# New keys of four kv heads in one transpose, softmax division behind attention, V gathered by half sequences

**Profiler page.** How to read it: one execution, slowest core, us unless ns; L and a number is a source line. 1 busy time by engine, 2 the same in 40 slices (tenths; PEclk the granted TensorE clock), 3 DMA queues, 4 the chain that set the end, 5 groups by cost and what they waited for, 6 DMA issues and landing times.

```text
span 1349.0 us, 27955 instructions
## 1 busy us (share of the span) xinstructions
PE 1234.5 (92%) x8104; PEld 1077.2 (80%) x8104; DVE 964.5 (71%) x2000; ACT 835.3 (62%) x1758; POOL 685.6 (51%) x661
## 2 busy tenths in 40 slices
PE   2889998899999999989999999999898989699998
PEld 0567786688779999989898998989898988588873
DVE  6367886688518988989898988889898952233362
ACT  2156687688638777777777777777777752222310
POOL 0246788788404666767576766667576720000000
PEclk9889999999999999999999999999999999799999
DMA  8999658754443868686877878677868764655101
GB/s 344 412 341 324 247 174 253 251 172 147 138 136 112 278 223 281 228 281 222 283 239 252 270 237 278 218 264 237 290 202 279 250 193 164 194 146 154 34 1 62
DMA packets 205693, 297.13 MB, mean 220 GB/s; under 512 B 17444, under 2 KB 165284, under 8 KB 197540
## 3 DMA queue, kind: packets, MB, share of 16 engines
q1 hardware_dynamic: 186306, 228.27, 50.9%
q0 software_dynamic: 18432, 67.12, 14.4%
q10 hardware_dynamic: 866, 0.79, 0.2%
HBM read 249.98 MB, written 46.14 MB: 220 GB/s over the span
## 4 chain that ended last, share of the span: by engine, by line
PE 36%; POOL 26%; issue 20%; DMA 5%; SPq 4%; DVE 4%; ACT 3%; POOLq 1%; DVEq 0%; ACTq 0%
PE proj_ps L811 15%; POOL probs L586 14%; PE acc L923 10%; POOL vt L540 9%; DMA vt<-vcache,v_now 3%; PE acc L960 2%; PE l_ps L799 2%; PE o_ps L895 2%; PE turn_ps L821 2%; POOL v_now L535 1%; PE s_ps L871 1%; SPq L360 1%; SPq L517 1%; DMA o_raw<-o_scratch 1%; PE pt_ps L881 1%
## 5 line engine op out<-in xcount | busy, mean ns | idle before, releaser
L586 POOL TENSOR_TENSOR probs<-probs,inverse 128x544 f32<-128x544 f32 x256 | 280.5, 1096 | 269.2 <-DVE inverse L1141 264.3
L895 PE MATMUL o_ps<-probs_t,vt 128*128 128x128 f32 x2560 | 333.2, 278 | 44.3 <-DMA vt<-vcache,v_now 43.5
L895 PEld LDWEIGHTS o_ps<-probs_t,vt 128*128 128x128 f32 x2560 | 308.9, 193 | 51.0 <-issue 25.6
L1122 DVE TENSOR_TENSOR k_lo<-kt,k_hi 128x544 fp32r<-128x544 f32 x256 | 339.5, 1326 | 1.5 <-ACT k_hi L690 1.5
L733 ACT ACTIVATE probs_t<-pt_ps 128x640 f32<-128x640 f32 x256 | 180.4, 705 | 162.3 <-PE pt_ps L881 162.1
L741 ACT ACTIVATE probs<-probs,low 128x544 f32<-128x544 f32 x256 | 189.5, 740 | 0.3 <-DVE low L1144 0.3
L1144 DVE CUSTOM_DVE_ANT_0 probs<-s_ps,mask 128x544 f32<-128x544 f32 x256 | 180.8, 706 | 9.1 <-PE s_ps L871 9.1
L881 PE MATMUL pt_ps<-const,probs 128*128 128x128 f32 x1280 | 183.8, 275 | 0.1
L811 PE MATMUL proj_ps<-w_hi,x1t_hi 128*128 128x512 f32 x384 | 163.0, 425 | 13.4 <-DVE x1t_lo L1051 9.8
L540 POOL DMA_INDIRECT vt<-vcache,v_now x128 | 164.2, 1283 | 20.5 <-issue 7.8
L871 PE MATMUL s_ps<-k_hi,q_hi 128*128 128x288 f32 (+1 forms) x512 | 169.3, 331 | 3.5 <-DVE low L1144 3.1
(11 more groups left out here) (103 smaller groups left out, 2020.3 us busy)
## 6 DMA issues: line engine op xcount, KB each, us to landing
kt<-kcache SPq DMA_DIRECT2D x512, 128.0 KB, 4.2
w_sb<-w SPq DMA_DIRECT2D x33, 1024.0 KB, 10.9
w_raw<-wqkv SPq DMA_DIRECT2D x22, 1024.0 KB, 6.0
qk_scratch<-staged SPq DMA_DIRECT2D x80, 256.0 KB, 3.1
q_raw<-qk_scratch SPq DMA_DIRECT2D x32, 512.0 KB, 4.8
o_scratch<-o_sb SPq DMA_DIRECT2D x31, 512.0 KB, 4.5
o_raw<-o_scratch SPq DMA_DIRECT2D x7, 2048.0 KB, 12.0
wo_raw<-wo SPq DMA_DIRECT2D x8, 1024.0 KB, 5.1
```

Of the source, the lines that this page charges most:

```text
L586: pool.tensor_tensor(probs[:, r, 0:KEYS], probs[:, r, 0:KEYS], inverse[:, r:r + 1].to_broadcast([P, KEYS]), ALU.mult)\
L895: last = pe.matmul(o_ps[n % 2][:, 0:P], vt[:, c, j, hk * D:(hk + 1) * D], probs_t[:, n % 2, j * P:(j + 1) * P], start=(j == 0), stop=(j == ...
L1122: dve.tensor_tensor(k_lo[:, r].rearrange("d (a b) -> d a b", b=PSIZE), kt[:, c, :, hk * PSIZE:(hk + 1) * PSIZE], k_hi[:, r].bitcast(F32).r ...
```

**Starting point.**

| what | value |
|---|---|
| median of three runs | 1349.25 us (1340.32 to 1356.73) |
| the profiled execution | 1349.0 us span |
| busy share of the span | PE 92%, PEld 80%, DVE 71%, ACT 62%, POOL 51% |
| from 560 to 800 us (240 us of stage B) | PE 223.59, DVE 213.29, ACT 184.64, POOL 160.30 us busy; DMA share 0.75, 255 GB/s |
| from 1200 to 1250 us (50 us of stage C) | PE 50.00, DVE 17.11, ACT 14.55, POOL 0.00 us busy; DMA share 0.60, 166 GB/s |
| K pages, 128 KB each, issue to landing | 4.2 us |
| four heads of the attention's output, 2048 KB | 12.0 us |
| four heads of Wo, 1024 KB | 5.1 us |
| stage C, longest wait of ScalarE for loaded output | 17.0 us, once |

**Computes.**

```python
q, k, v = x @ Wq.T, x @ Wk.T, x @ Wv.T       # 32 query heads, 8 kv heads, D = 128
q, k = rope(rmsnorm(q, q_norm_w)), rope(rmsnorm(k, k_norm_w))
kc, vc = k_cache[block_table], v_cache[block_table]      # 16 pages of 32 keys: 512 cached keys
k_all, v_all = concat([kc, k]), concat([vc, v])          # 544 keys, the last 32 are the new ones
scores = einsum('bqhd,bkhd->bhqk', q, repeat(k_all, 4)) * SCALE    # masked by cache_seqlens
probs = softmax(scores)
o = einsum('bhqk,bkhd->bqhd', probs, repeat(v_all, 4))
x = x + o.reshape(32, 32, 4096) @ Wo.T
```

**Modification.**

- A pair's 512 cached keys take four transposes and four products with V. The 32 new keys of four kv heads are copied by GpSimd into one 128 x 128 tile, transposed once, copied once, and multiplied by four products that each use 32 rows of the array; each adds to its own PSUM bank. The four banks of output are copied by VectorE in one instruction per four pairs.
- The probabilities stay undivided. The row sums of all 256 pairs are kept, transposed and inverted once behind the attention, stored, and loaded in stage C as a broadcast over all partitions (2048 KB for each four heads); GpSimd multiplies the loaded output of each head with them, ahead of ScalarE's split.
- V is kept in four buffers of half a sequence (four kv heads), gathered in rows of 2 KB instead of 4 KB. The gathers of half k+3 are issued behind the copy of the new columns of half k.
- The new values are stored in four transfers per unit instead of one, and loaded for all 128 partitions. VectorE writes one spare column ahead of each row bound.

```diff
...
         kt = sb("kt", [P, 2, SLOTS, HK * PSIZE])
-        vt = sb("vt", [P, 2, NCH, HK * D])
+        vt = sb("vt", [P, UNITS_KEPT, NCH, PER * D])
+        vn = sb("vn", [P, 2, HALVES, D])
...
-        probs = sb("probs", [P, 4, NCH * P])
+        probs = sb("probs", [P, 2 * PER, KEYS])
...
         mask = sb("mask", [P, 2, KEYS])
         low = sb("low", [P, 4])
-        total = sb("total", [P, 4])
-        inverse = sb("inverse", [P, 4])
         probs_t = sb("probs_t", [P, 2, NCH * P])
+        new_t = sb("new_t", [P, 2, P])
...
+        total = sb("total", [P, HK * NB])
+        inverse = sb("inverse", [P, HK * NB])
         s_ps = stage_b.enter_context(nc.psum_tensor("s_ps", [P, 2 * HID], F32))
-        pt_ps = [stage_b.enter_context(nc.psum_tensor(f"pt_ps{i}", [P, 2 * HID], F32)) for i in range(2)]
-        o_ps = [stage_b.enter_context(nc.psum_tensor(f"o_ps{i}", [P, HID], F32)) for i in range(2)]
+        pt_ps = [stage_b.enter_context(nc.psum_tensor(f"pt_ps{i}", [P, HID], F32)) for i in range(2)]
+        o_ps = stage_b.enter_context(nc.psum_tensor("o_ps", [P, PER, HID], F32))
...
+        new_ps = o_ps[:, PER - 1, P:2 * P]
...
             def load_new_v(b, c):
-                sp.dma_start(vt[0:SEQ, c, NCH - 1], v_dram[bass.ds(b * SEQ, SEQ), :]).then_inc(s_vnew[c], 16)
+                sp.dma_start(vn[:, c], v_dram[bass.ds(b, 1)].rearrange("o f h s d -> (o h s) f d"))\
+                  .then_inc(s_vnew[c], 16)
...
                 sp.wait_ge(s_square, u + 1)
-                sp.dma_start(v_dram[t * P:(t + 1) * P, h * HID:(h + 1) * HID], square[:, c])\
-                  .then_inc(s_vstored[c], 16)
+                for b in range(TB):
+                    sp.dma_start(v_dram[TB * t + b, h].rearrange("h s d -> s h d"),
+                                 square[SEQ * b:SEQ * b + SEQ, c].rearrange("s (h d) -> s h d", d=D))\
+                      .then_inc(s_vstored[c], 16)
...
+            def load_inverse(k, c):
+                sp.dma_start(inv_b[c].rearrange("p b n -> p (b n)"),
+                             inv_dram[bass.ds(k, 1), :].partition_broadcast(P)).then_inc(s_oin[c], 16)
...
-            for ks in (slice(0, 1), slice(1, HK)):
-                sp.wait_ge(s_o, HK * (NB - 1) + ks.stop)
-                sp.dma_start(o_dram[NB - 1, :, ks.start * P:ks.stop * P],
-                             o_sb[:, 1, ks].rearrange("d k n -> d (k n)")).then_inc(s_ostored[1], 16)
-                if ks.start == 0:
+            sp.wait_ge(s_inv, 1)
+            for f in range(HALVES):
+                sp.dma_start(inv_dram.rearrange("k (b n) -> (k b) n", n=P)[f * P:(f + 1) * P],
+                             inverse[:, f * P:(f + 1) * P]).then_inc(s_invout, 16)
+            for f in range(HALVES):
+                sp.wait_ge(s_o, HALVES * (NB - 1) + f + 1)
+                heads = slice(f * PER, (f + 1) * PER)
+                sp.dma_start(o_dram[NB - 1, :, heads.start * P:heads.stop * P],
+                             o_sb[:, 1, heads].rearrange("d k n -> d (k n)")).then_inc(s_ostored[1], 16)
+                if f == 0:
+                    sp.wait_ge(s_invout, 16 * HALVES)
+                    load_inverse(0, 0)
                     for c in range(2):
                         sp.wait_ge(s_ostored[c], 16 * NB // 2)
                     load_heads(0, 0, slice(NB - 2, NB))
             sp.wait_ge(s_ostored[1], 16 * (NB // 2 + 1))
             load_wo(1, 1)
             load_heads(1, 1)
+            load_inverse(1, 1)
...
                     sp.wait_ge(s_olo, HEADS * (i - 1) + G * (c + 1))
                     load_wo(2 * i + c, c)
                     load_heads(2 * i + c, c)
+                    load_inverse(2 * i + c, c)
...
-            def gather(c, j):
-
-                pool.indirect_dma_start(vt[:, c, j], None, vcache,
-                                        bass.IndirectOffsetOnAxis(ap=v_now[:, c, j:j + 1], axis=0))\
-                    .then_inc(s_v[c], 16)
+            def gather(c, f, j):
+
+                k = c * HALVES + f
+                pool.indirect_dma_start(vt[:, k, j], None, vcache.rearrange("r (f n) -> (r f) n", f=HALVES),
+                                        bass.IndirectOffsetOnAxis(
+                                            ap=v_now[:, c, f * NCH + j:f * NCH + j + 1], axis=0))\
+                    .then_inc(s_v[k], 16)
...
+            def new_columns(t, x):
+                k, y, z = TP // PER * t + x, x + UNITS_KEPT - 1, x + UNITS_KEPT
+                mine = TP // PER * t + y
+                fetch = not isinstance(mine, int) or UNITS_KEPT <= mine < GROUPS
+                rows = z % HALVES == 0 and (not isinstance(mine, int) or mine + 1 < GROUPS)
+                if rows:
+                    for f in range(HALVES):
+                        pool.wait_ge(s_v[(z + f) % UNITS_KEPT], 16 * NCH * (2 * t + z // UNITS_KEPT))
+                if fetch:
+                    pool.wait_ge(s_rows, TB * t + y // HALVES + 1)
+                    pool.wait_ge(s_pv, PER * (mine - UNITS_KEPT + 1))
+                if after_start(k - 1):
+                    pool.wait_ge(s_nt, k - 1)
+                pool.wait_ge(s_exp, PER * (k + 1))
+                columns = probs[:, x % 2 * PER:x % 2 * PER + PER, L:KEYS]
+                pool.tensor_tensor(new_p[:, x % 2], columns, one[:, 0:1].unsqueeze(1).to_broadcast([P, PER, PSIZE]),
+                                   ALU.mult).then_inc(s_newp, 1)
+                if rows:
+                    rows_of(TB * t + z // HALVES, z // HALVES % 2)
+                if fetch:
+                    for j in range(NCH):
+                        gather(y // HALVES % 2, y % HALVES, j)
+
             def tile(t):
-                for n in range(TP):
-                    p, r = TP * t + n, n % 4
-                    m = n // HK + 1
...
+            def head(i, n):
+
+                c, g = n // G, n % G
+                if g == 0:
+                    pool.wait_ge(s_oin[c], 48 * (i + 1) + (16 if c == 0 else 0))
+                cols = slice(g * SEQ, (g + 1) * SEQ)
+                pool.tensor_tensor(o_raw[c][:, :, cols], o_raw[c][:, :, cols], inv_b[c][:, :, cols],
+                                   ALU.mult).then_inc(s_onorm, 1)
+
...
-                    act.activation(probs_t[:, n % 2], pt_ps[n % 2][:, 0:NCH * P], ACT.Copy)\
-                       .then_inc(s_ptc, 1)
+                    act.activation(probs_t[:, n % 2], pt_ps[n % 2][:, :], ACT.Copy).then_inc(s_ptc, 1)
+                    if n % PER == 1:
+                        k = TP // PER * t + (n - 2) // PER
+                        act.wait_ge(s_nt, k + 1)
+                        if after_start(k - 1):
+                            act.wait_ge(s_pvn, k - 1)
+                        act.activation(new_t[:, (n - 2) // PER % 2], new_ps, ACT.Copy).then_inc(s_ntc, 1)
...
-                    act.activation(probs[:, n % 4, 0:KEYS], probs[:, n % 4, 0:KEYS], ACT.Exp,
-                                   bias=low[:, n % 4:n % 4 + 1], scale=-1.0,
-                                   accum_out=total[:, n % 4:n % 4 + 1]).then_inc(s_exp, 1)
+                    mine = probs[:, n % (2 * PER)]
+                    act.activation(mine, mine, ACT.Exp, bias=low[:, n % 4:n % 4 + 1], scale=-1.0,
+                                   accum_out=total[:, bass.ds(n % HK * NB + TB * t + n // HK, 1)])\
+                       .then_inc(s_exp, 1)
...
                 c, g, h = n // G, n % G, HEADS * i + n
-                if g == 0:
-
-                    act.wait_ge(s_oin[c], 32 * (i + 1) + (16 if c == 0 else 0))
+                act.wait_ge(s_onorm, h + 1)
...
             def turn_probs(p, n):
-                pe.wait_ge(s_norm, p + 1)
+                pe.wait_ge(s_exp, p + 1)
...
-            def values(p, n, arrived):
-
-                hk, c = n % HK, n // HK % 2
-                if hk == 0:
-                    pe.wait_ge(s_v[c], 16 * (NCH - 1) * arrived)
-                    pe.wait_ge(s_vnew[c], 16 * arrived)
+            def turn_new(k, n):
+                pe.wait_ge(s_newp, k + 1)
+                if after_start(k):
+                    pe.wait_ge(s_o, k)
+                pe.transpose(new_ps, new_p[:, n % 2].rearrange("p h s -> p (h s)"), ident)\
+                  .then_inc(s_nt, 1)
+
+            def values(p, k, n, arrived):
+
+                f, h = n // PER % UNITS_KEPT, n % PER
+                if h == 0:
+                    pe.wait_ge(s_v[f], 16 * NCH * arrived)
+                    if after_start(k):
+                        pe.wait_ge(s_o, k)
+                if h == PER - 1:
+                    pe.wait_ge(s_ntc, k + 1)
                 pe.wait_ge(s_ptc, p + 1)
-                if after_start(p - 1):
-                    pe.wait_ge(s_o, p - 1)
                 for j in range(NCH):
-                    last = pe.matmul(o_ps[n % 2][:, 0:P], vt[:, c, j, hk * D:(hk + 1) * D],
-                                     probs_t[:, n % 2, j * P:(j + 1) * P],
-                                     start=(j == 0), stop=(j == NCH - 1))
```

(128 more changed lines are left out.)

51 lines of the change are left out of this document (13 added, 38 removed).

**Predicted.** The prediction took TensorE to bound the attention, with VectorE and DMA close behind; 1349 us less 100 saved there plus 28 added (25 in stage C, 3 for inversion and V stores) gave 1277 us, between 1232 and 1330.

**Outcome.** New time over old: 0.968, so faster.

The changed kernel takes 1303.07 us (median of four runs, 1300.01 to 1307.7) against 1347.19 us of the kernel before on the same chip: a ratio of 0.968, 95% interval 0.964 to 0.972. It is 44 us faster.

What follows compares the result with a forecast made beforehand.

Steps and rivals of the forecast that it cites:

- TensorE bounds a slot of 2.41 us, and V's late landing and the recovery behind it make it 2.73: Attention, kernel before: TensorE needs 2.41 us per pair between stalls; late V (27.8 us over 18 sequences) and recovery make 2.74.
- The slot falls to 2.20 to 2.35 us: Attention, TensorE's time per pair after the change: about 2.35 us if the small operations run one after another, 2.2 if overlapping.
- V's stall goes, because V is asked for eleven slots ahead: Attention: V is requested eleven slots before its use, so TensorE's stall for V should go.
- VectorE lands near 2.1 to 2.2 us a pair, DMA near 2.05: Attention, busy time per pair: VectorE falls from 2.43 us to 2.1 to 2.2; DMA would be busy about 2.05.
- A pair takes 2.35 us and 100 us are saved: Attention: with three limits close, 2.35 us per pair was taken; 256 x 0.39 us saves 100 us.
- scenario of the other side: Attention pairs stay at 2.7 us through K and V transfers or VectorE, stage C loses 45 us: about 1385 us; slower 0.07.
- Stage C loses 25 us, through the bytes of the inverses: Stage C: 2 MB more per four heads; about 8 us loading plus 2 us GpSimd at two uncovered loads, 25 us altogether.
- Inversion and fourfold stores cost about 3 us: Outside the attention's saving: inverting the row sums and storing V fourfold add about 3 us.

**Why the prediction was right, and which terms were mis-sized.**

The main cause of the outcome, 44 us faster: the attention stage became 78.7 us shorter (695.1 to 616.4 us from first to last scores), and the stages around it gave 35.6 us back.

The 78.7 us are nearly what the kernel before lost to its stalls for V and in the slots behind them: 255 slots of its undisturbed 2.41 us would be 614.6 us, 80.5 less than its stage took. The largest single part shown is the softmax multiplication that GpSimd no longer does in the attention. With that alone taken out of the kernel before (one column multiplied instead of 544) the stage fell by 48.4 us. TensorE's wait for V fell by 29 of these, from 43.5 to 14.5 us. VectorE's `k_lo`, the subtraction that forms the low part of K, fell from 1.33 to 0.72 us, and two of the three slots behind a stall fell from about 2.6 to 2.42 us. That this makes up the other 19 us is read from rows.

The further 30 us come with V's earlier gathers and TensorE's shorter slot, less a new wait; no run takes these apart. The slot fell from 2.41 to 2.27 us, 36 us over 256 pairs, and the remaining waits for V vanished. But then the reload of the K buffers set the pace. It takes 19.4 us where it was followed through, and 22.1 us at the end of a round of SyncE's loop, and a sequence of TensorE's work only 18.2. With the page numbers read ahead of the wait for the freed buffer the stage fell by 25.5 us and the wait for K by 24.6. So little of the 36 us arrived: 84 us of TensorE's work added to the changed kernel cost 46, and the first 38 took the place of waits. No run had the slot of 2.41 us with the rest of the change, so this is an estimate.

Point by point:

- **TensorE bounds a slot of 2.41 us, and V's late landing and the recovery behind it make it 2.73.** Right. Without GpSimd's multiplication the undisturbed slots of the kernel before stayed at 2.42 us, while the wait for V and the slots behind it shrank. Why the slots behind a stall are longer the prediction did not say: VectorE is the later engine in them.
- **The slot falls to 2.20 to 2.35 us.** Right, 2.27 us. The four 32-row products overlap in part.
- **V's stall goes, because V is asked for eleven slots ahead.** It went, and asking early is needed: asked for one half sequence ahead instead of three, the changed kernel waited 129.5 us for V and its stage took 156 us longer. But the multiplication alone had already cost two thirds of the wait of the kernel before. The prediction counted it only as a load on VectorE, and so missed this cause. The kernel before with early gathers and its multiplication kept was not run, so the shares of the two are open.
- **VectorE lands near 2.1 to 2.2 us a pair, DMA near 2.05.** VectorE was overrated: 444.77 us busy in the stage, 1.74 a pair. DMA was right: a share of 0.84 of 2.417 us is 2.03.
- **A pair takes 2.35 us and 100 us are saved.** Mis-sized: 2.417 us and 78.7 us. The step that failed is the check of what else could hold the shorter slot. VectorE and the bytes of DMA were counted, but not the time from a freed K buffer to its refill. SyncE's pause ahead of its first transfer, two further transfers and 16 issues take 14.8 of 19.4 us there, and the bytes play little part: from 600 to 900 us the mean DMA share rose to 0.89 when the reads were moved. This turn-around could have been put beside 8 slots ahead of the run; the prediction named K's transfers only in its scenario of the other side.
- **Stage C loses 25 us, through the bytes of the inverses.** The size was near (30.2 us) by luck, as the reason was mostly wrong. With six of the eight loads of inverses left out the stage fell by 3.6 us; with the multiplication left out and the loads kept, by 12.5 us. GpSimd took 2.89 us for a head instead of the 2 us counted, and slowed VectorE's subtraction beside it from 1225 to 1795 ns. A further 11.4 us is the later first head, behind sums, inverse, store and load in series; the prediction did not see that the kernel before had issued this load ahead of the end of the attention. The trace shows the order; no run changed it. The remaining 6 us are open, beside the 3.6 of the loads.
- **Inversion and fourfold stores cost about 3 us.** The start of the attention moved 5.4 us in the profiled execution; other kernels with the same first stage began it between 400.6 and 405.4, so this is known only to a few us. The inversion itself lies behind the attention, in the series of the point before.

VectorE and GpSimd at the same SBUF fit a rule of the Trainium skill. "SBUF — State Buffer", section "Who interferes with whom", says that a VectorE instruction with two SBUF inputs contends with a GpSimd instruction that reads SBUF. The trace agrees: `k_lo`, two SBUF inputs, took 1326 ns beside the multiplication and 721 without it, while the row bound, which reads PSUM and SBUF, took 706 ns in the kernel before and 719 ns after.

**What to carry to other kernels.**

Before an engine's slot is shortened, compare the new length of a round of the buffers with the whole turn-around of each buffer: from the last reader through the issuing queue's own work to the landing, not the bytes alone. Look at the turn-around at the end of a loop's round too, since the longest one makes the wait. An elementwise instruction on an engine that also issues gathers can cost twice: it delays the gathers behind it, and it can slow another engine's instructions. And work that is moved behind a stage because it then needs fewer instructions starts a serial chain there if it needs results of the whole stage; look at what the next stage had started early.

**What the runs showed of the hardware that was not expected.**

- The four 32-row products (eight passes) took 0.43 us where eight full passes took 0.89, by the chain of the changed kernel:

```profile
641.50 0.89 PE o_ps L965 x8
642.39 0.43 PE o_ps L975 x8
```

  "TensorEngine Tiling (Array Packing)" of the Trainium skill, section "Key Properties", says that different tiles can load weights and multiply in parallel. The trace agrees that they overlap; here the gain was twofold and not fourfold.
- SyncE's pause ahead of the first transfer, in which its program reads 16 page numbers into registers, took 5.3 us, more than the 4.6 us in which the last of 16 pages landed. At the end of a loop's round it took 8.5 us.
- Behind waits of TensorE its granted clock was lower. Behind the idle 19.25 us ahead of the first product with Wo, it was 0.50 from 1045 to 1049.5 us, the lower level of 1.2 GHz, and a product took 0.63 us; then it was 1.00, the level of 2.4 GHz, and a product took 0.39. Over the attention it was 0.90 with 129.5 us of waits for V, 0.98 in the changed kernel, and 1.00 with the page numbers read early.
- VectorE's subtraction of 128x544 took 1.20 to 1.75 us beside GpSimd's multiplication and 0.72 us without it. In stage C one subtraction of 128x1024 took 3.39 us beside it, against 1.22 us.
